# Eleven of thirteen routing groups moved into the attention steps, with six indirect scatters in a row behind the masks of heads 4 to 7

**Profiler page.** How to read it: one execution, slowest core, us unless ns; L and a number is a source line. 1 busy time by engine, 2 the same in 40 slices (tenths; PEclk the granted TensorE clock), 3 DMA queues, 4 the chain that set the end, 5 groups by cost and what they waited for, 6 DMA issues and landing times. The chain is left out here.

```text
span 3448.7 us, 71226 instructions
## 1 busy us (share of the span) xinstructions
PE 2833.4 (82%) x22549; PEld 1956.8 (57%) x22549; DVE 2228.1 (65%) x4807; ACT 1820.0 (53%) x3711; POOL 1600.5 (46%) x2202
## 2 busy tenths in 40 slices
PE   4998599999999999999999996433431799997899
PEld 3988456566656666566656553332331788886222
DVE  2555566666666666666666663755563788887664
ACT  3664255555555555555555543533431688886654
POOL 0000454555455545555555432366667466665343
PEclk9999699999999999999999997555555899999555
DMA  6663655655566556655565542332324344443984
GB/s 137 171 170 88 79 65 75 75 75 67 72 74 78 68 70 75 78 69 67 76 75 74 68 60 67 99 97 85 97 70 114 116 131 129 132 128 104 267 229 119
DMA packets 316969, 344.04 MB, mean 100 GB/s; under 512 B 46434, under 2 KB 271700, under 8 KB 313124
## 3 DMA queue, kind: packets, MB, share of 16 engines
q1 hardware_dynamic: 286020, 271.79, 44.8%
q0 software_dynamic: 29568, 59.00, 5.2%
q10 hardware_dynamic: 1120, 9.63, 1.0%
HBM read 157.11 MB, written 101.82 MB: 75 GB/s over the span
## 5 line engine op out<-in xcount | busy, mean ns | idle before, releaser
L1008 DVE TENSOR_REDUCE a_mx<-a_sm 128x2 f32<-128x546 f32 x768 | 555.8, 724 | 308.0 <-PE a_sm L786 276.2
L856 ACT ACTIVATE a_p<-a_st 128x546 f32<-128x546 f32 x768 | 478.7, 623 | 299.1 <-PE a_st L783 275.9
L783 PE MATMUL a_sm<-a_kst,a_qst 96*128 96x273 bf16 x1536 | 362.2, 287 | 51.3 <-DVE a_mx L1008 41.3
L1689 POOL DMA_INDIRECT results_scratch<-x_y,x_rows x304 | 294.0, 967 | 215.1 <-ACT x_y L1780 144.3
L1299 POOL DMA_INDIRECT sorted_scratch<-r_x,r_slot_of x312 | 297.1, 952 | 111.8 <-issue 93.0
L644 POOL TENSOR_SCALAR_AFFINE_SELECT a_p<-a_p 128x508 f32<-128x508 f32 (+1 forms) x384 | 242.2, 655 | 220.7 <-ACT a_p L856 220.7
L783 PE MATMUL a_st<-a_qst,a_kst 98*128 98x273 bf16 x1536 | 315.8, 288 | 27.8 <-ACT a_p L856 22.4
L692 POOL TENSOR_TENSOR a_parts<-a_qkr,a_parts 96x1092 bf16<-96x1092 f32 x64 | 144.7, 2261 | 364.5 <-DVE a_parts L984 364.5
L786 PE MATMUL a_sm<-neg_diag,ident_bf 128*128 128x128 bf16 x1536 | 309.2, 222 | 0.0
L783 PEld LDWEIGHTS a_sm<-a_kst,a_qst 96*128 96x128 bf16 x1536 | 150.7, 98 | 191.2 <-DVE a_mx L1008 139.5
L207 PE MATMUL t_prod<-t_w,t_pixT 128*128 128x191 f32 x1176 | 216.5, 334 | 24.8 <-ACT t_pixT L303 12.0
(11 more groups left out here) (234 smaller groups left out, 6871.0 us busy)
## 6 DMA issues: line engine op xcount, KB each, us to landing
a_qst<-a_parts SPq DMA_DIRECT2D x384, 102.4 KB, 4.5
a_kst<-a_parts SPq DMA_DIRECT2D x384, 102.4 KB, 5.4
t_pix<-x SPq DMA_DIRECT2D x42, 896.0 KB, 18.7
x_rows<-sorted_scratch SPq DMA_DIRECT2D x76, 416.0 KB, 3.4
f_r<-results_scratch SPq DMA_DIRECT2D x78, 336.0 KB, 8.7
r_h<-mixed_scratch SPq DMA_DIRECT2D x39, 336.0 KB, 4.5
f_h<-mixed_scratch SPq DMA_DIRECT2D x39, 336.0 KB, 6.0
out<-f_y SPq DMA_DIRECT2D x39, 336.0 KB, 3.7
```

The costliest lines, as they stand in the source:

```text
L783: last = pe.matmul(bank[:, t, 0:NT], left[0:rows, h, TILES[t]], right[0:rows, h, 0:NT], start=True, stop=not mask)
L856: nc.scalar.activation(prob[h // HG][:, h % HG], st[:, :, 0:NT], ACT.Exp).then_inc(exp_done, 1)
L1008: nc.vector.tensor_reduce(mx[:, :, h], sm[:, :, 0:NT], AX.X, ALU.max).then_inc(max_done, 1)
L1689: nc.gpsimd.indirect_dma_start(out=kept["results"][:, :], out_offset=bass.IndirectOffsetOnAxis(ap=rows[b % XB][:, t, E:E + 1].bitcast(I32) ...
```

**Timings so far.**

| What | Value |
| --- | --- |
| Time, median of 3 runs | 3449.28 us (3443.22 to 3454.46) |
| The profiled execution's own time | 3450.46 us |
| Its span in the trace | 3448.7 us |
| TensorE busy (granted clock 0.871 on average) | 2833.4 us, 82% |
| VectorE busy | 2228.1 us, 65% |
| ScalarE busy | 1820.0 us, 53% |
| GpSimd busy | 1600.5 us, 46% |
| Indirect scatters of routing | 312, 297.1 us of GpSimd |

**Reference program.**

```python
h = tokenize(x)                                   # (64, 196, 192)
h = concatenate([h, txt], axis=1)                 # (64, 273, 192)
# attention: 12 heads of 16, no token but token 0 attends to itself
n = layernorm(h)
q, k, v = split(n @ w_qkv + b_qkv)
a = softmax(where(mask, -inf, (q @ k.T) * scale[head]))
h = h + (a @ v) @ w_proj + b_proj
# experts
n = layernorm(h)
routing = softmax(gelu(n @ w1 + b1) @ w2 + b2)    # 8 experts
top-2 gates, divided by (their sum + 1e-8)
moe = sum over the 2 experts of gate * (gelu(n @ down_w[e] + down_b[e]) @ up_w[e])
h = h + layernorm(n + moe) * gamma + beta
```

**Patch.** Eleven of the thirteen routing groups are computed within the attention steps, on tokens whose images are finished. A group is three pieces of 448 tokens. A piece is loaded from the attention's output at step `LOAD_STEP`, gets its statistics and is normalised one step later, and is transposed (units `T0`, `T1`) a step after that; when the third piece is there, the units `H0` to `H2` (w1 and Gelu) and `L` (w2) follow behind heads 9 and 10. VectorE's 38 gate operations of a group are handed out over the heads of three steps, and unit `P` sums the counts. Its scatters are issued six a step over four steps, in a row, behind the mask of heads 4 to 7. In these groups the product with w1 is two plain float32 matmuls in place of five on split parts. All engines' step loops are written out (before, all but TensorE's were loops of four steps), and the four banks are taken in the order of use. The attention output is added into the residual's buffer, and two buffers that were separate (`a_ho`) are gone. The routing stage keeps the last two groups, and splits the expert weights behind them. In the expert stage the semaphores of the results' scatters go by the buffer of y. The diff's core:

```diff
+    ROUTING = [[], ["P", "T0", "T1"], [], [], [], [], [], [], [], ["H0", "H1", "H2"], ["L"], []]
+    assert sorted(sum(BEFORE + AFTER, [])) == sorted(FRONT + MAXIMA + CORE + FINISH)
+
+    LOAD_STEP = [(PIECE * (n + 1) - 1) // NT + 5 for n in range(PIECES)]
+    LOAD = {at: n for n, at in enumerate(LOAD_STEP)}
+    STATS = {at + 1: n for n, at in enumerate(LOAD_STEP)}
+    TURN = {at + 2: n for n, at in enumerate(LOAD_STEP)}
+    WINDOW_STEP = LOAD_STEP[G - 1::G]
+    WINDOW = {at + 2: g for g, at in enumerate(WINDOW_STEP)}
+    CHOICE = {at + 3: g for g, at in enumerate(WINDOW_STEP)}
+    PREFIX = {at + 4: g for g, at in enumerate(WINDOW_STEP)}
+    HALF = C // 2
+    SCATTER = {at + 5 + 2 * j + i: (g, j, HALF * i) for g, at in enumerate(WINDOW_STEP) for j in range(TOP_K)
+               for i in range(2)}
+    SECOND = {at + 7: g for g, at in enumerate(WINDOW_STEP)}
...
-            return ORDER.index(unit) % NB
+            return PLACE[unit, self.s] // NB
+
+        def bank(self, unit):
+            return PLACE[unit, self.s] % NB
+
+    PLACE = {}
+    for s in range(NI + R):
+        for h in range(H):
+            for name in BEFORE[h] + AFTER[h] + ROUTING[h]:
+                if Step(s).has(name):
+                    PLACE[name, s] = len(PLACE)
 
     def half(image):
 
         n, k, r = image
...
+                if st_.s in LOAD:
+                    n = LOAD[st_.s]
+                    i, last = n % XR, st_.s - 5
+                    for image in (last - 1, last):
+                        sp.wait_ge(stored[image % 2], 32 * (image // 2 + 1))
+                    if n >= XR:
+                        gone = n - XR
+                        for j in range(TOP_K):
+                            sp.wait_ge(scattered[j][gone % G], 16 * TT * (gone // G + 1))
+                    else:
+                        sp.wait_ge(gate_zeros, GATE_ZEROS)
+                    dma(xn[i][:, :, 0:E], src[PIECE * n:PIECE * (n + 1)].rearrange("(p t) e -> p t e", t=TT), piece_in[n % G])
...
+            def deviation(n):
+                pool.wait_ge(r_stats, 2 * TT * (n + 1))
+                nc.gpsimd.tensor_scalar(r_veps[:], r_mv[:, :, 1], LN_EPS, None, ALU.add).then_inc(r_pool, 1)
+                pool.wait_ge(r_pool, 2 * n + 1)
+                nc.gpsimd.tensor_tensor(kept["scale"][:, TT * n:TT * (n + 1)], r_veps[:], minus_half[0:TR, 0:1].to_broadcast(
+                    [TR, TT]), ALU.pow).then_inc(r_pool, 1)
+
+            def scatter(s, first, count):
+
+                if s not in SCATTER:
+                    return
+                g, j, at = SCATTER[s]
+                for c in range(at + first, at + first + count):
+                    n, t = G * g + c // TT, c % TT
+                    if j == 0:
+                        pool.wait_ge(gate_step, GATE_OPS * (g + 1))
+                    else:
+                        pool.wait_ge(second_ready, 2 * (n + 1))
+                    if t == 0:
+                        wait(pool, scattered[j][n % G], 16 * TT * g)
+                    nc.gpsimd.indirect_dma_start(
+                        out=kept["sorted"][:, :],
+                        out_offset=bass.IndirectOffsetOnAxis(ap=slot[j][g % 2][:, c:c + 1], axis=0),
+                        in_=xn[n % XR][:, t, :], in_offset=None).then_inc(scattered[j][n % G], 16)
...
                 if st_.next is not None:
                     normalise(st_.next, st_)
                 if st_.core is not None:
                     mask_self(1, st_.core)
+                scatter(st_.s, 0, HALF)
...
+                if kind == "T":
+                    n = TURN[st_.s]
+                    pe.wait_ge(xn_ready, TT * (n + 1))
+                    for t in range(TT):
+                        last = pe.transpose(wb[0:96, t * TR:(t + 1) * TR], xn[n % XR][:, t, j * 96:(j + 1) * 96],
+                                            ident[0:TR, 0:TR])
+                elif kind == "H":
+                    n = G * WINDOW[st_.s] + j
+                    turned = Step(LOAD_STEP[n] + 2)
+                    for half_turned in ("T0", "T1"):
+                        pe.wait_ge(work_free[turned.bank(half_turned)], turned.turns(half_turned) + 1)
+                    for f in range(2):
+                        last = pe.matmul(wb[0:RH, 0:PIECE], w1_sb[:, f, :], xT[n % G][:, f, :], start=(f == 0), stop=(f == 1))
+                elif kind == "L":
+                    for i in range(G):
+                        pe.wait_ge(work_free[st_.bank(f"H{i}")], st_.turns(f"H{i}") + 1)
+                    for c in range(C):
+                        last = pe.matmul(wb[0:TR, c * NE:(c + 1) * NE], xT[c // TT][:, 0, c % TT * TR:(c % TT + 1) * TR],
+                                         w2_sb[:], start=True, stop=True)
+                elif kind == "P":
+                    pe.wait_ge(gate_step, GATE_OPS * PREFIX[st_.s] + AT_EXCLUSIVE)
+                    both, before = (v[part][:].rearrange("p e c -> p (e c)") for part in ("both", "exclusive"))
+                    pe.matmul(wb[:, 0:NE * C], sum_before[:], both, start=True, stop=False)
+                    pe.matmul(wb[:, 0:NE * C], sum_all[:], before, start=False, stop=True)
+                    last = pe.matmul(wb[:, NE * C:NE * (C + 1)], sum_all[:], v["inclusive"][:, :, C - 1],
+                                     start=True, stop=True)
+                elif kind == "t":
...
+                if not st_.has(name) or name[0] not in "tqvnxsTH":
                     return
                 act.wait_ge(work_ready, st_.seq(name) + 1)
                 kind, j = name[0], int(name[1])
                 wb = work[st_.bank(name)]
-                if kind == "x":
+                if kind == "T":
+                    n = TURN[st_.s]
+                    if n >= G:
+                        act.wait_ge(work_ready, Step(WINDOW_STEP[n // G - 1] + 2).seq("L") + 1)
+                    ins = nc.scalar.copy(xT[n % G][:, j, :], wb[0:96, 0:PIECE])
+                elif kind == "H":
+                    ins = nc.scalar.activation(xT[j][:, 0, :], wb[0:RH, 0:PIECE], ACT.Gelu, bias=b1_sb[:, 0:1])
...
+                    if h == 0 and st_.s in CHOICE:
+                        g = CHOICE[st_.s]
+                        act.wait_ge(gate_step, GATE_OPS * g + AT_SHIFTED)
+                        nc.scalar.activation(v["routing"][:], v["routing"][:], ACT.Exp).then_inc(ex_ready, 1)
+                    if h >= H - TT and st_.s in STATS:
+                        n, t = STATS[st_.s], h - (H - TT)
+                        act.wait_ge(shift_ready, n + 1)
+                        at = slice(TT * n + t, TT * n + t + 1)
+                        nc.scalar.activation(xn[n % XR][:, t, 0:E], xn[n % XR][:, t, 0:E], ACT.Identity,
+                                             bias=kept["shift"][:, at], scale=kept["scale"][:, at]).then_inc(xn_ready, 1)
 
...
                 rows = slice(THIRD, 128)
                 nc.vector.tensor_tensor(hn_st[rows, 1, 0:NT], hnT[rows, 1, 0:NT], hn_top[rows, 1, 0:NT], ALU.subtract
                                         ).then_inc(hn_low_third, 1)
+
+            def piece_statistics(n):
+                i = n % XR
+                dve.wait_ge(piece_in[n % G], 16 * (n // G + 1))
+                for t in range(TT):
+                    nc.vector.bn_stats(r_bst[:, t, :], xn[i][:, t, 0:E]).then_inc(r_stats, 1)
+
+            def piece_moments(n):
+                dve.wait_ge(r_stats, 2 * TT * n + TT)
+                wait(dve, r_pool, 2 * n)
+                for t in range(TT):
+                    nc.vector.bn_aggr(r_mv[:, t, :], r_bst[:, t, :]).then_inc(r_stats, 1)
+
+            def piece_shift(n):
+                dve.wait_ge(r_pool, 2 * (n + 1))
+                dve.wait_ge(r_stats, 2 * TT * (n + 1))
+                columns = slice(TT * n, TT * (n + 1))
+                nc.vector.scalar_tensor_tensor(kept["shift"][:, columns], r_mv[:, :, 0], -1.0, kept["scale"][:, columns],
+                                               ALU.mult, ALU.mult).then_inc(shift_ready, 1)
+
+            def target(n, j):
+
+                return nc.vector.tensor_scalar(xn[n % XR][:, :, E].bitcast(I32), token_of[:],
+                                               float(PIECE * n + TOKENS * j), None, ALU.add)
+
+            def second(n):
+
+                dve.wait_ge(scattered[0][n % G], 16 * TT * (n // G + 1))
+                columns = slice(TT * (n % G), TT * (n % G + 1))
+                nc.vector.tensor_copy(xn[n % XR][:, :, E + 1], gate2[n // G % 2][:, columns]).then_inc(second_ready, 1)
+                target(n, 1).then_inc(second_ready, 1)
+
+            def of_token(name):
+                return v[name][:].unsqueeze(1).to_broadcast([TR, NE, C])
+
+            def over_experts(name):
+                return v[name][:].rearrange("p e c -> p c e")
+
...
+                lg, prefix = work[window.bank("L")], work[prefix_at.bank("P")]
+                dve.wait_ge(work_ready, window.seq("L") + 1)
```

(132 more changed lines are left out.)

340 lines of the change are left out of this document (223 added, 117 removed).

**Estimate beforehand.** TensorE was taken to bound the attention steps, with routing a serial stage of its own. Sum: 3449 - 385 (routing) + 193 (steps: 110 + 50 + 33) = 3257 us; predicted 3255 us, range 3180 to 3345 us.

**After the run.** The kernel now needs 4.4% less time.

The kernel after takes 3294.64 us in the median of 4 runs (3287.61 to 3311.55), against 3451.87 us before (3443.22 to 3456.08): a ratio of 0.9555, 95% interval 0.9524 to 0.9587. The profiled execution took 3311.55 us, the longest of its four, so the two traces differ by 139 us (3450.46 - 3311.55) and the medians by 157. What is read from the trace after is therefore up to 17 us too long in all.

The account below looks back on a forecast made before the run.

Parts of the forecast that it names:

- Eleven groups at 37.7 us each: Routing stage: 11 of its 13 groups move into the attention steps, so about 415 us leave the stage.
- 30 us of weight splits laid open: Routing stage: 16 expert weight splits and the last two groups' second scatters, hidden before, now stand behind them, estimated 30 us.
- what is left of the stage: Routing stage after the change: should shrink from 550 us to some 165 us, a gain of 385 us.
- TensorE's added work: Attention steps: transposes, w1 matmuls, small and prefix matmuls cost an estimated 10 us a group, 110 us in all.
- Gelu and its table loads: Attention steps: three Gelus bring a table load and another back before the next head's Exp, about 3 us a group, 33 us.
- I count nothing for: Attention steps: six scatters, 5.7 us of GpSimd, land in 5.8 us a step of its waiting; no cost counted.
- The gate operations: Attention steps: 38 a group plus statistics fit VectorE on average, but one score bank couples it to TensorE; 50 us allowed.
- The strongest way to the other side: Attention steps: gate operations, Gelu burst and scatters stall TensorE 7 us or more in 54 steps, ending near 3500 us; slower 0.06.

**Why the prediction was right, and which of its terms were not.**

**Direction and size.** The sum was 3257 us, the forecast 3255 us, the median 3294.64 us (3451.87 before), inside 3180 to 3345. It held because its largest term was sound: a serial stage in which TensorE stood mostly idle (busy 188 of 553 us) was replaced by work in steps with room. Eleven groups at 37.7 us each were to leave 415 us, less 30 us of weight splits laid open. In the trace the routing stage fell from 553 to 132 us, a saving of 421 us where 385 had been counted: what is left of the stage takes 132 us where I had 165. This is the main cause of the 4.5% gain. Some of the closeness is luck: the steps took on 84 us more than forecast (277 in place of 193), the stage gave 36 us more than forecast, and the two errors offset each other in part.

**TensorE's added work, forecast at 110 us.** It was put on the right engine, and near in size. The transposes are hidden in most steps: twelve steps that have them and no window work grew by 0.4 us on average. What shows is the window step, the one that computes w1, Gelu and w2 of a group: 4.8 us at head 9 for six float32 matmuls of 448 columns, 3.2 us at head 10 with the twelve of 8 columns, 8.0 x 11 = 88 us. With one w1 matmul of two left out, head 9's extra fell to 2.5 us, though the whole kernel, at 3289.57 us, can't be told from 3294.64.

**The clock was not in the sum.** I took the steps' full clock, 1.00 before, as given. Behind the small w2 matmuls score matmuls took 0.45 us in place of 0.28, and TensorE's granted clock was 0.61 over the 14 us that followed (0.5 is 1.2 GHz, 1.0 is 2.4 GHz), although the engine had been busy in all of the 8 us that end there, the small matmuls among them:

```profile
1298.00:1306.00 8.00, 8.00 (x69) 5.66 (x68) 1.05 (x2) 3.88 (x7) 4.23 (x5) 0.83 1.11 136
```

With nine of the twelve left out the clock there stayed at 1.00, the kernel took 3244.25 us, and the steps shrank by 5.2 us a group, of which the matmuls themselves had filled 1.9 us. The Trainium skill, TensorE: Matmul & The Clock Gate, section "Part 1: The HAM clock gate", ties the gate to how busy the engine has recently been. Taken by the profile's busy time, that would have kept the clock up in this row; the measurement decides, and it shows the fall in or right behind these small matmuls in 8 of 11 groups, and in none without nine of them. Of the 5.2 us, 2.7 us a group and 30 us in all lie at the heads behind the matmuls (head 11 and the step after it); they were missing from the sum.

The clock took more than that. Windows view from the first to the last of the row maxima, first the kernel before, then the kernel after:

```profile
396.70:2099.30 1702.60, 1625.78 (x16099) 1018.52 (x16100) 1148.45 (x2386) 885.29 (x1876) 840.25 (x1433) 0.99 0.57 71
...
394.60:2372.30 1977.70, 1832.04 (x16825) 1140.55 (x16826) 1373.36 (x3160) 1026.38 (x2140) 1168.18 (x1749) 0.93 0.52 79
```

As the granted clock has two levels here, 0.93 is some 280 us at half clock in these 1977.7 us, against some 40 us before. An estimate from these rows: if TensorE set the pace in all of the added 240 us, the clock cost half of them, 120 us of the 277, and that is the upper bound. This share runs through the items below, since the clock also falls behind collisions.

**Gelu and its table loads, forecast at 33 us, cost next to nothing.** The table load of 1.28 us starts right behind the last Exp and is done 0.16 us after the first w1 matmul has started (1293.11 + 1.28 against 1294.23), the Gelu then waits 1.62 us for TensorE, and the w2 matmuls find all three results. I had added the ScalarE chain to a stretch that TensorE fills by itself.

**The step that failed: "I count nothing for" the scatters.** I had put their six at 6 x 0.95 = 5.7 us, just inside the 5.8 us a step that GpSimd waited. That left out the 0.30 us between two of them, which the lines of the kernel before showed already (93.0 us of idle time over 312), and in the steps a scatter took 1.1 us: six of them fill 8.3 us on average. So they don't fit. And that idle time was also what kept GpSimd's 2.27 us operation, the last part of q and k, at head 9, 0.1 us behind VectorE's split. Behind six scatters it starts 3.3 us after it and runs over heads 11, 0 and 1. There VectorE operations with no operand in PSUM stood still beside it: the second gate took 2.93 us in place of 0.17 in nine of the eleven groups, the copy of the gates 1.6 in place of 0.15, a part of the normalised tokens in two steps 2.97 in place of 0.44. The row maxima, read from PSUM, kept their 724 ns, but came later, and TensorE with them. Without the scatters the time was 3257.92 us and the steps were 45 us shorter. With all scatters in place and only that operation taken from GpSimd, 3.1 us of the 3.7 us at heads 0 and 2 of the window step came back too.

**The gate operations, forecast at 50 us as a lack of room on VectorE.** The loss is twice that, some 103 us in the step with 22 gate operations and the next, and at least 43 us of it have another cause than a full VectorE. With 82 us more work on VectorE, and that one operation gone from GpSimd, these two steps gave back 3.9 us a group, and the kernel took 3251.24 us, 43 us less. This part is the meeting with GpSimd, 2.7 us in the gate's step, and the clock behind it: it fell there in nine of the eleven groups and in none with the operation gone, and head 1 of the next step, which had been 2.3 us longer, gave back 1.5 us. Without the scatters another gate operation met the same GpSimd one and took 2.94 us. The Trainium skill, SBUF — State Buffer, section "SBUF: two separate sides", states that VectorE and GpSimd share a pair of ports as an exclusive lock, held for a whole instruction. The trace agrees: 0.17 us of work, 2.93 us of time. It also shows that coming first did not help: the second gate began during the sixth scatter, 0.49 us before the last part of q and k (1175.49 and 1175.98), and stood through the whole of it.

So the steps took on 277 us where I had 193. By place they are: 88 us at the heads with the w1 and w2 matmuls; 30 us of clock behind the small ones; 65 us at heads 0 and 2 of the steps with scatters (3.7 x 11 + 2.4 x 10), which the scatters bring by displacing another operation; and 6.3 - 1.7 + 4.8 = 9.4 us a group, 103 us, in the gate's step and the next; the last two steps were 9 us shorter. Without the scatters the 65 us were gone, but the gate's step and the next took 21 us of them back, since the collision only moved; that leaves the 45 us. Of the 103 us the run with that GpSimd operation made on VectorE gave back 43 us. How the remaining 60 us divide between the gate's operations, their collisions with other GpSimd work and the clock stays open.

The strongest way to the other side, stalls of 7 us or more in each of 54 steps, did not come: the 277 us are 5 us a step. By the prediction's own terms 7 us a step would have given 3449 - 385 + 378 = 3442 us, and not near 3500; that takes 8 us.

**What to carry to other kernels.**

Idle time on an engine is not free room when another operation has its place by waiting there: ask what moves when the gap is filled, and what it will then run beside. On this chip that question is sharp for GpSimd and VectorE operations that both work in SBUF; a long one on GpSimd (2.26 us) can hold a tiny one on VectorE (0.17 us of work, 2.94 us of time), and through a single score buffer the bounding engine. When small matmuls are put into a stretch at full clock, price the clock behind them as well as the matmuls.

**What the runs showed of the hardware that I had not expected.**

- Nine small w2 matmuls a group (8 columns each) less, 1.9 us of TensorE, gave back 5.2 us a group, and the granted clock behind them was 1.00 in place of 0.61. In the group shown TensorE was busy in all of the 8 us in which it fell.
- Scatters are slowed from the other side too: 1131 ns on average between 1200 and 1500 us, in the steps, against 952 ns in the routing stage before, and 2.01 us for one that met a VectorE subtraction of 1.28 us:

```profile
1168.63 2.01 POOL L788 DMA_INDIRECT sorted_scratch<-g_x,g_slot_of  x1 [0.31 <-issue]
...
1168.53 1.28 DVE L1169 TENSOR_TENSOR a_qkr<-a_qk,a_parts 96x1092 f32<-96x1092 f32 x1
```

- Taking 64 operations from GpSimd and giving VectorE 82 us more made the kernel 43 us faster, although VectorE was the second busiest engine.
